# Row norms folded into attention and feed-forward, and gated experts in eleven zero-filled chunks

## The edit

In layer 1, the block of the first row norm is gone: attention takes the statistics of each tile behind its output, and feed-forward normalises one group of five tiles ahead of its use. The block of the second norm is gone too: feed-forward takes the statistics of its own output and normalises each group while the next one is computed. The edge groups are dealt to three stages (11, 15 and 30), two of the 30 stand ahead of the first feed-forward product, and GpSimd gathers one group less ahead across the end of a block. In the gated experts, each half of the hidden width is five chunks of 128, and the last 42 columns of w1 and of w3 share an eleventh chunk of 106 (42, 22 of zeros, 42). w2 is laid out over 128 rows and loaded during routing, into space that two tables of routing gave up. TensorE waits for each output's copy by itself. In the graph rows of layer 0 a product over 64 rows is filled up with zeros to 128.

```diff
-LAYER1_GROUPS = (0, 11, 24, 27, 52, EG)
+LAYER1_GROUPS = (0, 11, 26, EG)
+FF_AHEAD = 2
@@ graph_rows
+            for k in range(3):
+                dve.memset(aggT[k][DE:, 2 * P:], 0.0).then_inc(filled, 1)
+            dve.memset(g_w[DE:, 2 * D:], 0.0).then_inc(filled, 1)
...
-                    w = P if q < 2 else DE
-                    mm = pe.matmul(p_out[i % 2][:, 0:D], aggT[i % 3][0:w, q * P:(q + 1) * P], g_w[0:w, q * D:(q + 1) * D],
+                    mm = pe.matmul(p_out[i % 2][:, 0:D], aggT[i % 3][:, q * P:(q + 1) * P], g_w[:, q * D:(q + 1) * D],
@@ keys_and_values; the same in attend
-            for e in range(0, groups[-1] + 3):
+            for e in range(0, groups[-1] + 2):
                 edge_sums.gather(pool, e)
@@ attend, vector
+            def measure(i):
+                dve.bn_stats(stats[:, i * 6:(i + 1) * 6], XN[:, i * D:(i + 1) * D])
...
                 tt(res[:, :], p_o[:, 0:D], ob[:, :], ALU.add).then_inc(taken, 1)
+                if i:
+                    measure(i - 1)
@@ feed_forward, vector
+            def norm_before(g):
+                dve.wait_ge(normed[0], (g + 1) * GT)
+                y = group(XN, g)
+                c.step(tt(y, y, over(gamma[0]), ALU.mult))
+                tt(y, y, over(beta[0]), ALU.add).then_inc(rows_ready, 1)
+
+            def norm_behind(g):
+                dve.wait_ge(normed[1], (g + 1) * GT)
+                y, x = group(XN, g), group(X, g)
+                c.did(tt(x, x, over(beta[1]), ALU.add))
+                c.step(tt(y, y, over(gamma[1]), ALU.mult))
+                c.did(tt(x, x, y, ALU.add))
...
+            scales(0, 0, NT, 0)
+            marks(ahead)
+            dve.wait_ge(rows_loaded, 64)
+            norm_before(0)
             dve.wait_ge(loaded, 32)
             for g in range(NG):
+                marks(share(g, 0))
+                if g + 1 < NG:
+                    norm_before(g + 1)
+                marks(share(g, 1))
+                if g:
+                    scales(1, (g - 1) * GT, g * GT, g - 1)
+                marks(share(g, 2))
+                if g:
+                    norm_behind(g - 1)
+                for part in range(3, M // 2 + 1):
+                    marks(share(g, part))
...
+                    c.did(dve.bn_stats(stats[1][:, i * 6:(i + 1) * 6], x))
+            scales(1, (NG - 1) * GT, NT, NG - 1)
+            norm_behind(NG - 1)
@@ feed_forward, scalar
+            def norm(k, g):
+                for i in range(g * GT, (g + 1) * GT):
+                    x = XN[:, i * D:(i + 1) * D]
+                    act.activation(x, x, ACT.Identity, scale=rstd[k][:, i:i + 1], bias=shift[k][:, i:i + 1]).then_inc(normed[k], 1)
@@ feed_forward, tensor
+            for e in ahead:
+                edge_sums.products(pe, e)
             for i in range(GT):
                 turn(i)
@@ routing, gpsimd (8 experts only)
+            if down_too:
+                pool.wait_ge(stored, NG * 16)
+                pool.wait_ge(back, NP)
+            for to, size in ((lanes, P), (places, tj)):
+                pool.iota(to[:, :], pattern=[[1, size], [0, HT]], base=0, channel_multiplier=0,
+                          allow_small_or_imprecise_dtypes=True).then_inc(numbered_c, 1)
@@ gated_experts
+HM = (HC - 1) * P
+HR = H0 - HM
+HB0 = 64
+HJ = HB0 + HR
+U0 = 2 * (2 * HM + HJ)
...
-            for e in range(E0):
-                sp.dma_start(down[0:HK, e * HC * D:(e + 1) * HC * D], w2[:, e * HC * D:(e + 1) * HC * D]).then_inc(loaded, 16)
...
                             if k == 0:
-                                pe.wait_ge(kept, r * 2)
-                        for q in range(HC):
-                            n = min(HK, H0 - q * HK)
+                                pe.wait_ge(kept[0], r)
+                        for q in range(HC - 1):
                             for c in range(2):
-                                o = (w * 2 + c) * H0 + q * HK
-                                mm = pe.matmul(p_h[k][0:n, (w * HC + q) * P:(w * HC + q + 1) * P], own_up[:, o:o + n],
-                                               xT[:, k * D + c * P:k * D + (c + 1) * P], start=(c == 0), stop=(c == 1))
+                                mm = product(p_h[k][:, w * HM + q * P:w * HM + (q + 1) * P],
+                                             pieces[w][0] + c * (HM + w * HJ) + q * P, P, c)
+                        if w:
+                            for c in range(2):
+                                mm = product(p_h[k][0:HJ, 2 * HM:2 * HM + P], pieces[1][0] + c * (HM + HJ) + HM, HJ, c)
                         mm.then_inc(h_made, 1)
...
+                    if k:
+                        pe.wait_ge(kept[1], r)
@@ build
-            routing.route(nc, const, X, None, moe_in[0], row_stats)
-            gated_experts(nc, const, routing, moe_in[0], moe_out[0], up, up_loaded, a["f0_w2"])
+            routing.route(nc, const, X, None, moe_in[0], row_stats, behind=(down_parts, down_loaded))
+            gated_experts(nc, const, routing, moe_in[0], moe_out[0], up, up_loaded, down, down_loaded)
...
-                layer_norm(nc, "ln3", XN, XN, a["m1_g1"], a["m1_n1"], edge_sums=edge_sums, groups=beside[2])
-                feed_forward(nc, const, XN, w1, w2, a["m1_b1"], a["m1_b2"], edge_sums, beside[3])
-                layer_norm(nc, "ln4", XN, X, a["m1_g2"], a["m1_n2"], add=X, edge_sums=edge_sums, groups=beside[4])
+                feed_forward(nc, const, XN, X, w1, w2, a["m1_b1"], a["m1_b2"], (a["m1_g1"], a["m1_n1"]),
+                             (a["m1_g2"], a["m1_n2"]), row_stats, edge_sums, beside[2])
```

More of the change, by code:

```diff
@@ L46 @@
 assert ET % (2 * HB) == 0 and NT % GT == 0 and ROWS % (9 * P) == 0
+H0 = 682
+E0, E1, H1 = 8, 16, 512
 MAXNORM = 0.9999899864196777
@@ L1452, in _, with attend @@
             into_kv(NT - 1)
-def attend(nc, const, XN, XNT, kv, q_w, q_bias, o_w, o_bias, edge_sums, groups):
+def attend(nc, const, XN, XNT, kv, q_w, q_bias, o_w, o_bias, stats, edge_sums, groups):
     HW = P + HEADS // 2
@@ L1485, in _ @@
         def _(pool):
-            for e in range(groups[0] + 2, groups[-1] + 3):
+            for e in range(groups[0] + 1, groups[-1] + 2):
                 edge_sums.gather(pool, e)
@@ L1561, in _ @@
             output(NT - 1)
+            c.settle()
+            measure(NT - 1)
         @block.scalar
@@ L1631, in _, with feed_forward @@
             output(NT - 1)
-def feed_forward(nc, const, XN, w1_, w2_, b1, b2, edge_sums, groups):
+def feed_forward(nc, const, XN, X, w1_, w2_, b1, b2, norm_in, norm_out, measured, edge_sums, groups):
     M = FF // P
@@ L1638, in feed_forward @@
         b1_, b2_ = m.sb("b1", [P, M]), m.sb("b2", [P, D])
+        gamma, beta = ([m.sb(f"{n}{k}", [P, D]) for k in range(2)] for n in ("gamma", "beta"))
+        stats = [measured, m.sb("stats", [P, NT * 6])]
+        mean, var, root, rstd, shift = ([m.sb(f"{n}{k}", [P, NT]) for k in range(2)] for n in ("mean", "var", "root", "rstd", "shift"))
         xT, hT, res = m.sb("xT", [P, 2 * GN]), m.sb("hT", [P, M * GN]), m.sb("res", [P, D])
@@ L1644, in feed_forward @@
             m.sem(n) for n in ("loaded", "chain", "turned", "kept", "h_made", "h_ready", "made", "taken"))
+        rows_loaded, rows_ready = m.sem("rows_loaded"), m.sem("rows_ready")
+        var_ready, root_ready, shift_ready, normed = ([m.sem(f"{n}{k}") for k in range(2)] for n in (
+            "var_ready", "root_ready", "shift_ready", "normed"))
         block = ctx.enter_context(nc.Block())
-        beside = spread(groups, NG * (M // 2 + 1))
+        ahead, beside = groups[:FF_AHEAD], spread(groups[FF_AHEAD:], NG * (M // 2 + 1))
         def share(g, part):
@@ L1652, in _ @@
         def _(sp):
+            for k, (g_, n_) in enumerate((norm_in, norm_out)):
+                sp.dma_start(gamma[k][:, :], row(g_)).then_inc(rows_loaded, 16)
+                sp.dma_start(beta[k][:, :], row(n_)).then_inc(rows_loaded, 16)
             sp.dma_start(b1_[:, :], b1).then_inc(loaded, 16)
@@ L1655, in _ @@
             edge_sums.feed(sp, groups)
+            edge_sums.finish(sp)
         @block.gpsimd
         def _(pool):
-            for e in range(groups[0] + 2, min(groups[-1] + 3, EG)):
+            for e in range(groups[0] + 1, EG):
                 edge_sums.gather(pool, e)
@@ L1664, in _, with scales @@
             c = Chain(dve, chain)
+            ts, tt, stt = dve.tensor_scalar, dve.tensor_tensor, dve.scalar_tensor_tensor
+            def scales(k, a, b, n):
+                st = stats[k][:, :].rearrange("p (i s) -> p i s", s=6)[:, a:b, :]
+                mean_, var_, root_, rstd_, shift_ = (x[k][:, a:b] for x in (mean, var, root, rstd, shift))
+                c.did(tt(mean_, st[:, :, 1], st[:, :, 4], ALU.add))
+                c.did(tt(var_, st[:, :, 2], st[:, :, 5], ALU.add))
+                c.step(tt(root_, st[:, :, 1], st[:, :, 4], ALU.subtract))
+                c.did(ts(mean_, mean_, 0.5, None, ALU.mult))
```

(72 more changed lines are left out.)

60 lines of the change are left out of this document (31 added, 29 removed).

## The program it belongs to

```python
# layer 0, experts: 8 experts, each row goes to two of them, H = 682
h1 = jnp.einsum('nc,ehc->neh', flat, w1)
h3 = jnp.einsum('nc,ehc->neh', flat, w3)
h = jax.nn.silu(h1) * h3
y = jnp.einsum('neh,ech->nec', h, w2)
...
# layer 1, mixer: linear attention, then
x = _layernorm(x + out, ln1_g, ln1_b)
ff = jax.nn.relu(x @ W1 + b1) @ W2 + b2      # W1 256 x 1024
x = _layernorm(x + ff, ln2_g, ln2_b)
```

## Where the time went without the edit

| | before |
|---|---|
| time, median of three runs | 2548.98 us |
| time of the profiled execution | 2537.88 us |
| its span | 2535.9 us |
| TensorE matmul busy | 1928.9 us (76%) |
| VectorE busy | 1259.7 us (50%) |
| ScalarE busy | 600.9 us (24%) |
| GpSimd busy | 1097.0 us (43%) |
| mean granted TensorE clock | 0.894 |

### Its profile

The page is one execution under the profiler, slowest core; times in us unless marked ns, Lnnn a source line. Parts: engine busy times, 40 slices in busy tenths (PEclk is TensorE's granted clock), DMA queues, the critical chain, the costliest instruction groups (busy, mean ns, idle before and its releaser), DMA issues. The chain is left out here.

```text
span 2535.9 us, 35184 instructions
## 1 busy us (share of the span) xinstructions
PE 1928.9 (76%) x10564; PEld 1575.2 (62%) x10565; DVE 1259.7 (50%) x2997; ACT 600.9 (24%) x1306; POOL 1097.0 (43%) x1074
## 2 busy tenths in 40 slices
PE   7089788888675799999971959849999474699950
PEld 7066566666343699999961637738888362588840
DVE  5433497877364233444337536652222655443327
ACT  0322234433431111111110211121211242133312
POOL 0177677777320122222211755656666411255522
PEclk9999899999786899999995989969999796799975
DMA  5254545555333111001115432323333318112242
GB/s 191 67 150 138 143 139 146 144 143 142 101 138 131 74 32 32 29 27 32 33 51 189 119 100 82 110 82 99 103 102 97 103 49 317 64 62 63 66 131 96
DMA packets 179069, 260.93 MB, mean 103 GB/s; under 512 B 74097, under 2 KB 142541, under 8 KB 176532
## 3 DMA queue, kind: packets, MB, share of 16 engines
q0 software_dynamic: 49344, 131.89, 18.3%
q1 hardware_dynamic: 108812, 86.18, 10.8%
q10 hardware_dynamic: 20808, 41.64, 4.5%
HBM read 205.68 MB, written 56.86 MB: 104 GB/s over the span
## 5 line engine op out<-in xcount | busy, mean ns | idle before, releaser
L668 POOL DMA_INDIRECT agg_message<-table,edges_src x784 | 781.3, 996 | 527.9 <-issue 223.3
L723 PE MATMUL agg_partial<-agg_message,agg_onehot 128*128 128x321 f32 (+1 forms) x1568 | 436.9, 433 | 116.3 <-DMA agg_message<-table,edges_src 60.9
L723 PEld LDWEIGHTS agg_partial<-agg_message,agg_onehot 128*128 128x128 f32 x1568 | 315.1, 204 | 227.3 <-issue 134.1
L2339 PE MATMUL ex_p_h<-ex_xT,ex_own_up 128*114 128x128 f32 (+1 forms) x2688 | 302.7, 275 | 17.4 <-DVE ex_y L2384 16.4
L2339 PEld LDWEIGHTS ex_p_h<-ex_xT,ex_own_up 128*114 128x114 f32 (+1 forms) x2688 | 297.9, 179 | 27.8 <-issue 27.8
L2289 POOL DMA_INDIRECT ex_x<-moe_in,route_token_at x58 | 57.0, 982 | 353.4 <-PE ex_p_x L2320 285.7
L2378 DVE COPY ex_own_up<-moe_up 128x1364 f32 x114 | 99.2, 871 | 213.2 <-PE ex_p_h L2339 211.5
L699 DVE TENSOR_SCALAR agg_onehot<-edges_node,edges_rel,edges_weight 128x128 f32<-128x128 f32 x392 | 106.5, 360 | 131.0 <-PE agg_partial L726 126.8
L733 ACT COPY agg_span<-agg_partial 128x321 f32<-128x321 f32 (+1 forms) x112 | 44.8, 400 | 422.6 <-PE agg_partial L726 412.1
L2368 ACT ACTIVATE ex_gate_h<-ex_p_h 114x640 f32<-114x640 f32 x112 | 48.7, 487 | 387.1 <-PE ex_p_h L2339 387.1
L2445 POOL DMA_INDIRECT ex_x<-moe_in,route_token_at x66 | 64.5, 977 | 173.6 <-PE ex_p_x L2476 93.9
(11 more groups left out here) (503 smaller groups left out, 3160.1 us busy)
## 6 DMA issues: line engine op xcount, KB each, us to landing
agg_message<-table,edges_src POOLq DMA_INDIRECT x784
agg_message<-in_edge_rows SPq DMA_DIRECT2D x56, 224.0 KB, 4.3
moe_up<-in_f_w ACTq DMA_DIRECT2D x8, 1364.0 KB
sums<-agg_span SPq DMA_DIRECT2D x56, 160.5 KB, 2.8
moe_up<-in_f_w ACTq DMA_DIRECT2D x4, 2048.0 KB
moe_down<-in_f_w SPq DMA_DIRECT2D x4, 2048.0 KB
sums<-agg_span SPq DMA_DIRECT2D x56, 128.0 KB, 2.0
comb_got<-moe_out SPq DMA_DIRECT2D x10, 640.0 KB, 7.7
```

The source lines that it names most:

```text
L668: pool.indirect_dma_start(out=to[:, k * w:k * w + D], out_offset=None, in_=self.table, in_offset=bass.IndirectOffsetOnAxis(ap=self.edges.s ...
L723: mm = pe.matmul(to, hot[:, k * P:(k + 1) * P], msg[:, k * w:(k + 1) * w], start=(k == 0), stop=(g == 0 and k == GE - 1))
L2339: mm = pe.matmul(p_h[k][0:n, (w * HC + q) * P:(w * HC + q + 1) * P], own_up[:, o:o + n], xT[:, k * D + c * P:k * D + (c + 1) * P], start=( ...
```

## Measured

The edit saved 4.4% of the run time.

The changed kernel took 2426.91 us (median of ten runs, 2423.97 to 2432.09). The ratio is 0.9561, with a 95% interval of 0.9538 to 0.9583: 4.4% faster, some 110 us. The profiled execution of the changed kernel took 2435.67 us, its span is 2434.0 us, and it was slower than all ten timed runs. The difference of the two spans is 101.9 us.

What follows compares the result with a forecast made beforehand. Both changed places were taken as bound by TensorE, with stretches of near idleness between. Layer 1 saves 48 us and the experts 49 (17 + 16 + 16), 97 in sum: 2549 - 97 = 2452 us, range 2420 to 2492.

Steps and rivals of the forecast that it cites:

- The norms of layer 1: Layer 1: 107 us of two norms go, edge groups, remaining norms and waits for VectorE come back; 48 us saved.
- the two norm stages: Layer 1: the norms around feed-forward, 51 and 56 us with TensorE nearly idle; all 107 us go.
- the seven edge groups: Layer 1: the norms' edge groups come back at 3.9 us each, 27 us, of which attention may hide a few.
- a head before feed-forward and a tail behind it: Layer 1: scales and norm of the first five tiles, norm of the last five, one block end: some 25 us back.
- TensorE waiting on VectorE: Feed-forward: VectorE's work grows from 74 to some 130 us, and TensorE waits some 7 us for it.
- Eleven chunks: Gated experts: twelve chunks cost 302.7 us, eleven 277 us at 113 ns a product; 17 us taken, not the full 25.
- The doubt about wide products: Gated experts: 128-wide products might cost 121 ns, as in the second experts, and then eleven chunks save nothing.
- The wait for the copy: Gated experts: the wait for the output's copy, 0.61 us a round over 27 rounds, goes; 16 us saved.
- The wait for w2: Gated experts: the 16 us wait for w2 goes, since routing leaves time to load it.
- Zero filling in the graph rows: Graph rows: filling with zeros was counted as worth nothing.
- The way to the other side: Feed-forward: VectorE becomes the limit, costing 98 us not 7; with wide chunks saving nothing as well, about 2560 us.

Runs made afterwards that it cites:

- 12 wide chunks: The changed kernel with a twelfth chunk, 128 wide, its result unused, in each tile of the gated experts: 2447.5 us, ratio 0.9653.
- late load: The changed kernel with w2, over 128 rows, loaded at the start of the experts' block again and not during routing: 2431.0 us, ratio 0.9561.
- the cut load: The changed kernel with w2 loaded at the start of the experts' block, each of eight loads cut into 114 and 14 rows: 2462.82 us, ratio 0.972.

## Review

### Why the prediction was right, and where it was not

The forecast was 2452 us, 97 us less than 2549, in a range of 2420 to 2492; the kernel took 2426.91 us, a ratio of 0.9561 (0.9538 to 0.9583) to the kernel before. Of the 25 us between the two, 12 lie in the start: the 2549 was the median of three runs, and ten runs gave 2537. The saving was 110 us and not 97.

The main cause stands as forecast in two halves. In the gated experts TensorE no longer waits, neither for the copy of the last output nor for w2, and has one chunk in twelve less to do: routing and these experts became 59.8 us shorter. In layer 1 the two norms no longer stand by themselves with TensorE nearly idle: 40.2 us shorter in the traces, and with layer 1 alone put back the kernel took 2463.36 us, 36 us more.

That the total came out so near is in part luck. The norms by themselves gave 22 to 28 us less than forecast, and what the forecast did not price (one group less gathered ahead, the zero fill of the graph rows) gave some 14 and 9 to 13 us more.

- **The norms of layer 1, 48 us forecast, about 26 by themselves.** The forecast took 107 us for the two norm stages. From attention's last product to feed-forward's first it was 50.2 us, and from the last product of feed-forward's block to the neighbour rows 48.7, together 98.9. What comes back was put at 59 us: 27 for the seven edge groups, 25 for a head before feed-forward and a tail behind it, and 7 for TensorE waiting on VectorE. It measured 68: head and tail 26 + 10 = 36 us, attention 14 us longer and feed-forward 17.6. These two sizes, 107 and 59 us, are the terms that the forecast had wrong here. The 68 can't be parted as the forecast did: two of the seven groups run in the head, and the five others, some 20 us by the forecast's 3.9 each, leave 12 us of the longer attention and feed-forward, where 7 were forecast. 98.9 - 36 - 31.6 leaves 31 of the 40 us; nearly all the rest, 8.5 us, came in front of attention. But 14 of the 40 are the next line's, which leaves about 26 by the traces and 20 by the timed runs. That is a difference: no run put the norms back and left the gathers.
- **One group less gathered ahead, not priced, some 14 us.** The next block began only 10.3 us behind GpSimd's last gather of a block, and TensorE stood idle meanwhile. With the gathers put back to three groups ahead the kernel took 2443.91 us, 17 us more, and layer 1 13.8 us more: TensorE's idle time in front of attention was 24.2 us and not 13.9, from attention's last product to feed-forward's first it was 28.4 us and not 26.1, and feed-forward itself was 1.5 us longer.
- **Eleven chunks, 17 us forecast, 18 measured.** A round of two tiles went from 16.94 to 15.42 us. Of that 0.86 us are the wait, and 0.66 the chunks: 0.66 x 28 = 18 us. The doubt about wide products was right in direction and small in size: 12 wide chunks took 0.24 us a round more than 12 narrow ones would, by an estimate from these rounds.
- **The wait for the copy, 16 us forecast, 19 to 23 measured.** The term was sized by the 0.61 us of its row. With the wait alone put back a round took 0.86 us more (0.86 x 27 = 23 us) and the kernel 2448.81 us. The idle time in front of the first product also took away the overlap of that product with the one before it.
- **The wait for w2, 16 us forecast, 20 measured, and a cause that the forecast did not see.** The forecast said that routing leaves time to load it. With the load moved back to the experts' block the kernel took 2431.0 us at a ratio of 0.9561, the changed kernel's own, and no product waited. With w2 over 128 rows as the only change to the old kernel it took 2515.18 us and not 2535.15, and the wait was gone. With each late load cut into 114 and 14 rows the wait was back, 29.26 us. So the zero fill of w2 is enough, and beside it the move gave nothing that could be measured. Whether the move alone would have been enough was not run. An estimate says that it would: the old load took some 41 us from its issue to the first product with it, in the changed kernel it is issued at 769.5 us, and that product comes at 823. The term had the wait's 16.3 us, and left out 3.2 us that the products behind it took longer, at a granted clock that had fallen to 0.50. The old load covered 114 rows and ran at some 160 GB/s; over 128 rows it ran at 415 GB/s. The Trainium skill (DMA: Bandwidth & Descriptors, Why a DMA increments its semaphore by 16 and not by 1) says that a transfer is spread over the largest number of engines up to 16 that divides the row counts of both its sides: 6 of 16 for 114 rows. The traces agree: where nothing else ran beside the 114-row loads, the 16 engines were busy 0.39 of the time at 159 GB/s in the kernel before and 0.38 at 157 GB/s in the cut load, and 6 / 16 is 0.375; 415 x 6 / 16 = 156 GB/s is the estimate by the page's rule.
- **Zero filling in the graph rows, nothing forecast, 9 us measured by the tiles and 14 in the timed runs.** With the third product over 64 rows again a tile took 1.97 us and not 1.62, with an idle time of 0.33 us before the 64-row weight load and another behind it, and the stage 60.3 us and not 51.6; the kernel took 2440.99 us. This term failed: the forecast put it at nothing without a reason, though the weight load's wait stood in the trace of the kernel before. The Trainium skill (TensorEngine Tiling (Array Packing), Key Properties) says that a change of tiling mode drains TensorE. By its list of modes 64 rows are one and 114 are not; the two idle times of each tile agree, and 114-row loads showed none. Loads of 128 rows by 64 columns, a mode in that list too, had no idle time before them, so of the two only the row count shows it here.
- **Given back in the second experts, 6.6 us, not forecast.** Their code is unchanged, but TensorE waited 11.1 us before their hidden products, nearly all of it "issue" (no cause in the profile), where it was 4.7 before. It follows the program, as far as one profile of each tells: 11 us in the changed kernel and the five variants with its layer 1 and its eleven chunks, 4.7 to 4.9 in the kernel before, in it with w2 over 128 rows, with twelve chunks, and with layer 1 put back. Why one program has it and another not stays open.
- **The way to the other side did not come.** The forecast would have failed if VectorE had become the limit of feed-forward. Its work there grew from 74 to 124 us, near the 130 forecast, and TensorE was still busy 279 of 288 us.

The terms add up: 42 us from the rounds, 20 from w2, 40 from layer 1, 9 from the graph rows and some 4 more there from a clock that rose earlier, less 7 in the second experts, are 108; the medians differ by 110. The two profiled spans differ by 102: in these two traces the changed kernel came 3 us later to its graph rows, and its routing took 2 us longer.

### What to carry to other kernels

Look at the row count of every transfer and product: w2 in 114 rows cost 20 us and a third product in 64 rows 9 us or more, and zeros up to 128 rows removed both. Before a load is moved earlier, read its GB/s: here the load was slow, and filling it up was enough. And where a block ends, see which engine ends last; a queue that runs ahead can be the one that holds the block open, and 14 us came from letting it run ahead less. A forecast that adds up many terms can come out near by terms that cancel: compare the terms and not only the sum.

### What the runs showed that was not expected

- A load over 114 rows moved some 160 GB/s with the 16 DMA engines busy 0.38 to 0.39 of the time, over 128 rows 413 to 419 GB/s, at the same place in the same program. Cut at row 114, the same bytes held TensorE up for 29.26 us.
- A weight load of 64 rows between loads of 128 rows had 0.33 us of idle time before it, and so had the next 128-row load.
- A wait of 0.61 us before a product cost 0.86 us of a round.
- A wait of 16.34 us cost another 3.2 us behind it, since the granted clock had fallen to 0.50.
- The same 64-row graph rows took 60.3 to 64.9 us in three traces, by when the granted clock rose from 0.50, and the filled ones 51.4 to 52.6 us in seven. A stretch that begins with TensorE idle should not be judged by one profile.
- A 128-wide f32 product cost some 2 ns more per instruction than one of 114 columns: 1.7 by the page's means, 2.5 by the rounds, an estimate.
